# Graph attention on one core: source rows added as transposes, score rows from two row groups, edge one-hots built on ScalarE

**Profile.** The page is one execution under the profiler, slowest core; times in us unless marked ns, Lnnn a source line. Parts: engine busy times, 40 slices in busy tenths (PEclk is TensorE's granted clock), DMA queues, the critical chain, the costliest instruction groups (busy, mean ns, idle before and its releaser), DMA issues.

```text
span 1820.3 us, 27573 instructions
## 1 busy us (share of the span) xinstructions
PE 1643.6 (90%) x8989; PEld 1162.4 (64%) x9033; DVE 1310.6 (72%) x3739; ACT 440.5 (24%) x760; POOL 466.1 (26%) x466
## 2 busy tenths in 40 slices
PE   3948999999999999997879999998999999999997
PEld 2625666666666666664467877776667676676764
DVE  6655887787787788885637768677777676776864
ACT  0104444444444444441221121111010000000000
POOL 0028666666766666640000000000000000000000
PEclk9979999999999999998899999998999999999999
DMA  5024333333333333322210000132122111101131
GB/s 183 0 77 113 103 104 100 102 101 103 96 92 101 102 99 105 105 72 106 80 47 26 13 26 13 72 112 106 52 93 77 52 55 69 48 30 52 39 108 43
DMA packets 51846, 140.09 MB, mean 77 GB/s; under 512 B 14492, under 2 KB 18076, under 8 KB 51808
## 3 DMA queue, kind: packets, MB, share of 16 engines
q1 hardware_dynamic: 30688, 75.95, 12.3%
q0 software_dynamic: 21120, 63.66, 12.1%
HBM read 127.22 MB, written 12.35 MB: 77 GB/s over the span
## 4 chain that ended last, share of the span: by engine, by line
PE 47%; DVE 2%; PEld 1%; issue 1%; ACT 1%; DVEq 0%; PEldq 0%; DMA 0%; ACTq 0%; SPq 0%
PE ps L1468 14%; PE ps L1450 14%; PE ps L1413 11%; PE ps L1435 3%; PE ps L1385 2%; PE ps L1459 1%; PE ps L1422 1%; DVE arena L1164 1%; DVE arena L1172 1%; PEld ps L1450 1%; PE ps L1394 0%; PEld ps L1435 0%; ACT arena L615 0%; DVE xs L1030 0%; DVE xs L1190 0%
## 5 line engine op out<-in xcount | busy, mean ns | idle before, releaser
L508 POOL DMA_INDIRECT slot<-xl_rows,arena x176 | 205.2, 1166 | 51.1 <-issue 46.8
L1450 PE MATMUL ps<-arena,slot 128*128 (+1 forms) x960 | 212.7, 383 | 2.9 <-ACT arena L666 2.9
L1468 PE MATMUL ps<-slot,arena 128*128 128x512 f32 x480 | 210.1, 596 | 5.6 <-DVE arena L1184 3.2
L508 POOL DMA_INDIRECT arena<-xl_rows,arena x176 | 201.9, 1147 | 49.7 <-issue 45.2
L575 ACT ACTIVATE arena<-ps 128x512 bf16<-128x512 f32 x352 | 181.6, 604 | 126.8 <-PE ps L1316 126.8
L1450 PEld LDWEIGHTS ps<-arena,slot 128*128 128x128 f32 x960 | 183.4, 192 | 28.6 <-issue 3.7
L1334 PE MATMUL ps<-arena 128*128 128x260 f32 x704 | 180.9, 400 | 19.7 <-DVE arena L949 19.7
L1164 DVE SCALAR_TENSOR_TENSOR arena<-arena 128x128 f32<-128x128 f32 x640 | 171.5, 345 | 12.2 <-DMA arena<-comp_rows 8.3
L1334 PEld LDWEIGHTS ps<-arena 128*128 128x128 f32 x704 | 130.7, 195 | 60.2 <-DVE arena L949 41.5
L1468 PEld LDWEIGHTS ps<-slot,arena 128*128 128x128 f32 x480 | 91.7, 191 | 115.4 <-issue 111.3
L1172 DVE SCALAR_TENSOR_TENSOR arena<-arena 128x128 f32<-128x128 f32 x480 | 136.8, 347 | 8.9
(11 more groups left out here) (241 smaller groups left out, 2355.6 us busy)
## 6 DMA issues: line engine op xcount, KB each, us to landing
arena<-comp_rows SPq DMA_DIRECT2D x40, 576.5 KB, 3.7
arena<-in_dst SPq DMA_DIRECT2D x44, 512.0 KB, 4.2
slot<-in_down_t POOLq DMA_DIRECT2D x3, 2048.0 KB, 8.7
slot<-in_up POOLq DMA_DIRECT2D x3, 2048.0 KB, 8.2
comp_rows<-arena SPq DMA_DIRECT2D x10, 576.5 KB, 2.9
xs<-in_x SPq DMA_DIRECT2D x4, 1024.0 KB, 10.6
out<-xs SPq DMA_DIRECT2D x4, 1024.0 KB
arena<-xl_rows,arena POOLq DMA_INDIRECT x176
```

What stands on the lines that cost most here:

```text
L508: pool.indirect_dma_start(gath[u][:, t, :], None, xl_dram[:, :], bass.IndirectOffsetOnAxis(ap=idx[u][:, t:t + 1], axis=0)).then_inc(g_in[u ...
L1450: last = pe.matmul(banks(6, 2)[:, j * GT:(j + 1) * GT], dn_s[q][:, k, j * P:(j + 1) * P], hg[:, k, :], start=(k == 0), stop=(k == KD - 1))
L1468: last = pe.matmul(banks(2 + 2 * i + n), v_t[:, b, i * P:(i + 1) * P], up_s[q][:, b, n * 512:(n + 1) * 512], start=(b == 0), stop=(b == EB ...
```

**Starting point.**

| what | value |
|---|---|
| median of 3 runs | 1824.2 us (1816.87 to 1824.93) |
| profiled execution | 1822.24 us, span 1820.3 us |
| mean granted TensorE clock | 0.975 of full |
| busy share PE / DVE / ACT / POOL | 90% / 72% / 24% / 26% |
| visits | 44 (one destination load each) |
| one visit, start of the source matmuls to that of the next | 405.21 to 421.13 us |
| ACT, mean of one: 128x32 / 128x512 / 128x1024 | 260 / 604 / 1017 ns |

**Task.**

```python
msg = xl[src] + xr[dst]                       # per edge, 4 heads x 64
act = where(msg > 0, msg, 0.2 * msg)
e = einsum('ehd,hd->eh', act, att)            # one score per edge and head
m = segment_max(e, dst)
p = exp(e - m[dst])
denom = segment_sum(p, dst)
out = segment_sum(p / denom[dst] * xl[src], dst) @ W_up
```

**Patch.** Three edits. The source rows are added into PSUM by matmuls flagged as transposes rather than by plain float32 matmuls with the identity. A score row is spread from a group of 32 partitions instead of all 128, and matmuls from two such groups follow each other in turn into two banks; the rows are laid out anew, and `pe_sums` of the visit before is cut in three pieces between them (before: two). The one-hots of the edges leave VectorE (`is_equal`): ScalarE builds them as relu(1 - |node - destination|) with eight Abs instructions, a drain and one Relu over 1024 columns, ahead of the relu of the messages.

```diff
@@ -89,6 +89,7 @@
         meanvar = sb("meanvar", [P, NT, 2])
         nrm = sb("nrm", [P, 4, NT])
         pace_act = sb("pace_act", [P, 1])
+        one_act = sb("one_act", [P, 1])
         pace_dve = sb("pace_dve", [P, 1])
         pace_pool = sb("pace_pool", [P, 2 * U], I32)
         zero_pool = sb("zero_pool", [P, 1], I32)
@@ -278,6 +279,9 @@
         g_in = [[sem(f"g_in_{u}a"), sem(f"g_in_{u}b")] for u in range(U)]
         g_free = [sem("g_free_a"), sem("g_free_b")]
         ohd_ready = sem("ohd_ready")
+        dcol_ready = sem("dcol_ready")
+        ohe_free = sem("ohe_free")
+        ohe_ready = sem("ohe_ready")
         mw_ready = sem("mw_ready")
         msg_ps = [sem("msg_ps_a"), sem("msg_ps_b")]
         relu_ready = [sem("relu_ready_a"), sem("relu_ready_b")]
@@ -475,6 +479,7 @@
             pool.memset(xs[:, NT - 1, :], 0.0).then_inc(x_pad0, 1)
             pool.memset(keys_s[:], 0.0).then_inc(keys_zero, 1)
             pool.memset(zero_pool[:], 0)
+            pool.memset(one_act[:], 1.0)
             pool.memset(att_b, 0.0).then_inc(attb_zero, 1)
             pool.memset(ident[:], 0.0).then_inc(const_ready, 1)
             pool.memset(ident_b[:], 0.0).then_inc(const_ready, 1)
@@ -571,8 +576,10 @@
                 act.activation(e_row, ps[:, 4, 0:WJ], ACT.Copy).then_inc(e_copied, 1)
                 act.wait_ge(fold_done, v + 1)
                 for k in range(2 * HEADS):
+                    i, j = k // NJ, k % NJ
+                    rows = score_r[:, j // 2, :].rearrange("p (h f n) -> p h f n", h=HEADS, f=2)[:, 2 * i:2 * i + 2, j % 2, :]
                     act.wait_ge(bc_ps, 8 * v + k + 1)
-                    act.activation(score_r[:, k // HEADS, (k % HEADS) * HT * P:(k % HEADS + 1) * HT * P], banks(ROW_BANK[k % 3]), ACT.Copy)\
+                    act.activation(rows, banks(ROW_BANK[k % 3]).rearrange("p (h n) -> p h n", h=2), ACT.Copy)\
                         .then_inc(bc_copied, 1)
 
             def act_factor(v):
@@ -583,12 +590,23 @@
                 act.wait_ge(z_ready, v + 1)
                 act.activation(wgt.rearrange("p t (h s) -> p (t h) s", s=SLOT)[:, :, HD], z_e, ACT.Exp).then_inc(p_ready, 1)
 
+
+            def act_edge_hots(par, v):
+                act.wait_ge(dcol_ready, v + 1)
+                act.wait_ge(ohe_free, v + 1)
+                for t in range(T):
+                    act.activation(oh_e[par][:, t, :], iota_row[:], ACT.Abs, bias=dcol_c[par][:, t:t + 1])
+                act.drain()
+                act.activation(oh_e[par], oh_e[par], ACT.Relu, scale=-1.0, bias=one_act[:]).then_inc(ohe_ready, 1)
+
             def act_front(at, after):
+                act_edge_hots(at.par, at.v)
                 act_relu(at.v, 0)
                 act_relu(at.v, 1)
                 act_scores(at.v)
 
             def act_both(at, before, after):
+                act_edge_hots(at.par, at.v)
                 act_relu(at.v, 0)
                 act_factor(before.v)
                 act_relu(at.v, 1)
@@ -900,6 +918,7 @@
                 dve.sem_inc(s, 1)
             for s in (idx_free, *g_free):
                 dve.sem_inc(s, U)
+            dve.sem_inc(ohe_free, 2)
             phase(dve, 1)
 
             def dve_one_hots(at):
@@ -910,7 +929,8 @@
                 dve.tensor_scalar(oh_d[par], drow, win_node[:, bass.ds(w, 1)], None, ALU.is_equal)
                 dve.tensor_scalar(xr_w[par].rearrange("p s n -> p (s n)"), xr3[:, bass.ds(w, 1), :, :].rearrange("p o s n -> p (o s n)"),
                                   1.0, None, ALU.mult).then_inc(ohd_ready, 1)
-                dve.tensor_scalar(dcol_c[par], dcol[:, bass.ds(c, T)], win_base[:, bass.ds(w, 1)], None, ALU.subtract)
+                dve.tensor_scalar(dcol_c[par], dcol[:, bass.ds(c, T)], win_base[:, bass.ds(w, 1)], -1.0, ALU.subtract, ALU.mult)\
+                    .then_inc(dcol_ready, 1)
                 dve.drain()
                 dve.sem_inc(drow_free, 1)
 
@@ -955,11 +975,11 @@
                 dve.tensor_scalar(mask, oh_d[par], -1.0, BIG, ALU.add, ALU.mult)
 
             def dve_mask_rows(v):
-                for b in range(2):
-                    dve.wait_ge(bc_copied, 8 * v + HEADS * (b + 1))
-                    rows = score_r[:, b, :].rearrange("p (h n) -> p h n", h=HEADS)
-                    dve.tensor_tensor(rows, rows, mask[:, b * HT * P:(b + 1) * HT * P].rearrange("p (h n) -> p h n", h=1)
-                                      .broadcast_to((P, HEADS, HT * P)), ALU.add)
+                for i in range(2):
+                    dve.wait_ge(bc_copied, 8 * v + HEADS * (i + 1))
+                    rows = score_r.rearrange("p b (h n) -> p b h n", h=HEADS)[:, :, 2 * i:2 * i + 2, :]
+                    dve.tensor_tensor(rows, rows, mask.rearrange("p (b h n) -> p b h n", b=2, h=1)
+                                      .broadcast_to((P, 2, 2, HT * P)), ALU.add)
 
             def dve_sums(at):
                 v, w = at.v, at.w
@@ -968,17 +988,13 @@
                 dve.tensor_tensor(av, av, m_s.rearrange("p (h o) -> p h o", o=1).broadcast_to((P, HEADS, SLOT)), ALU.mult)
                 dve.drain()
                 dve.wait_ge(sc_ps, v + 1)
+                dve.sem_inc(ohe_free, 1)
                 dve.tensor_tensor(av, av, ps[:, 7, 0:HEADS * SLOT].rearrange("p (h s) -> p h s", h=HEADS), ALU.add)
                 dve.drain()
-
-            def dve_edge_hots(par):
-                for t in range(T):
-                    last = dve.tensor_scalar(oh_e[par][:, t, :], iota_row[:], dcol_c[par][:, t:t + 1], None, ALU.is_equal)
 
             def dve_front(at, after):
                 dve_one_hots(at)
                 dve_mask(at.par, at.v)
-                dve_edge_hots(at.par)
                 dve_one_hots(after)
 
             def dve_both(at, before, after):
@@ -1281,7 +1296,7 @@
                 for k in range(KH):
                     for t in range(HT):
                         last = pe.matmul(ps[:, 2 * b + k, t * P:(t + 1) * P], gath[at.u][:, b * HT + t, k * P:(k + 1) * P], ident[:],
-                                         start=False, stop=(t == HT - 1), skip_group_check=True)
+                                         start=False, stop=(t == HT - 1), is_transpose=True, skip_group_check=True)
                 last.then_inc(msg_ps[b], 1)
 
             def pe_linear(u, v):
@@ -1303,19 +1318,23 @@
                                          start=False, stop=(k == KH - 1), skip_group_check=True)
                 last.then_inc(e_ps, 1)
 
-            def pe_score_rows(v, first=0, end=2 * HEADS):
-                for k in range(first, end):
-                    b, h = k // HEADS, k % HEADS
-                    if k == 0:
+
+
+            def pe_score_rows(v, first=0, end=HEADS):
+                for n in range(first, end):
+                    if n == 0:
                         pe.wait_ge(e_copied, v + 1)
-                    if k >= 3:
-                        pe.wait_ge(bc_copied, 8 * v + k - 2)
-                    o = banks(ROW_BANK[k % 3])
-                    for i in range(2):
-                        row = JP * (2 * b + i) + h
-                        last = pe.matmul(o[:, i * WJ:(i + 1) * WJ], ident_b[:, row:row + 1].broadcast_to((P, P)), e_row_b,
-                                         start=(i == 0), stop=(i == 1), skip_group_check=True)
-                    last.then_inc(bc_ps, 1)
+                    else:
+                        pe.wait_ge(bc_copied, 8 * v + 2 * n - 1)
+                    for f in range(2):
+                        for k in (2 * n, 2 * n + 1):
+                            i, j = k // NJ, k % NJ
+                            rows, row = slice(JP * j, JP * (j + 1)), JP * j + 2 * i + f
+                            last = pe.matmul(banks(ROW_BANK[k % 3])[:, f * WJ:(f + 1) * WJ],
+                                             ident_b[rows, row:row + 1].broadcast_to((JP, P)), e_row_b[rows, :],
+                                             start=(f == 0), stop=(f == 1), skip_group_check=True)
+                            if f == 1:
+                                last.then_inc(bc_ps, 1)
 
             def pe_exponents(par, v):
                 pe.wait_ge(mw_ready, v + 1)
@@ -1328,11 +1347,14 @@
                                      start=False, stop=(t == T - 1), skip_group_check=True)
                 last.then_inc(z_ps, 1)
 
-            def pe_sums(par, v, b):
-                pe.wait_ge(wg_ready[b], v + 1)
-                for t in range(b * HT, (b + 1) * HT):
+            def pe_sums(par, v, first, end):
+                for t in range(first, end):
+                    if t == 0:
+                        pe.wait_ge(ohe_ready, v + 1)
+                    if t % HT == 0:
+                        pe.wait_ge(wg_ready[t // HT], v + 1)
                     last = pe.matmul(ps[:, 7, 0:SUMS], oh_e[par][:, t, :], wgt[:, t, :], start=(t == 0), stop=(t == T - 1))
-                if b == 1:
+                if end == T:
                     last.then_inc(sc_ps, 1)
 
```

(14 more changed lines are left out.)

**Estimate beforehand.** VectorE's chain bounds a visit at 15.9 us; once shortened, TensorE does: 10.24 us, two halves of sums at 1.93, rows 0.82, less some 0.2, is 14.7 us. Over 44 visits 53 us less: 1772 us, range 1745 to 1806.

**After the run.** New time over old: 1.0459, so slower.

The changed kernel takes 1905.66 us (median of 4 runs, 1903.24 to 1910.81) against 1824.29 us: ratio 1.0459, 95% interval 1.0425 to 1.0494. It is slower by 81 us.

The account below looks back on a forecast made before the run.

Parts of the forecast that it names:

- VectorE's chain sets the pace of a visit, and shortened, the round closes through TensorE: Within a visit: VectorE's chain sets 15.9 us; with it shorter, TensorE closes the round at 14.7 us.
- The shorter sources give TensorE idle time ahead of the maxima: Source matmuls before the wait for the maxima: 2.1 us instead of 3.73, the saving mostly becoming TensorE idle time.
- The new order of the rows ahead of the sums was costed as instructions: Ahead of the last sums: twelve row matmuls cost as much as six, 0.82 us, less some 0.2 us of overlap.
- 10.24 us from the addition of the sums to the copied scores: From adding the last sums, through row masking, maxima, exponents and scores, to ScalarE's finished copy of the scores: 10.24 us.
- About 4.5 us from there round to the addition, 14.7 us a visit: After the copied scores: two halves of the sums at 1.93 us and row matmuls at 0.82, less some 0.2 us.
- 15.9 us a visit before, so 1.2 us less in each and 53 us in all: Whole visit: 15.9 us falls to 14.7 us, 1.2 us less, over 44 visits 53 us.
- ScalarE's added work has about 1 us of slack: ScalarE's edge one-hots, after its last row copy: 3 to 3.5 us in all, with about 1 us of slack expected.
- 1.65 us off VectorE's round: VectorE's round up to the next addition: moving the edge one-hots away takes 1.65 us off it.
- The warned-of way to a slower kernel: ScalarE instructions cost twice, relus late, scores 1.9 us later: visit 16.5 us, kernel about 1850 us; slower given 0.10.

**Why the prediction was wrong.**

The prediction was 1772 us, faster; the kernel took 1905.66 us, 4.6% slower than before.

**The main cause: TensorE's clock falls in nearly every visit (42 of 43, before 4), because the change leaves TensorE idle.** In one visit that was followed through, with source matmuls at 1.91 us instead of 3.73, TensorE waits 1.8 us for VectorE's maxima. With the score rows put ahead of the sums, it also waits 0.78 us for ScalarE's copy of the scores. Behind these waits the granted clock goes from 1.00 to 0.50, and the first four sums take 3.5 us instead of 2.0, on the path that VectorE waits for. Over the visits the clock is 0.86, against 0.99 before. The proof is the run in which nothing was taken away and twelve useless matmuls were put into the waits: the clock is 0.97 and falls in 11 visits, the first sums take 2.03 us, and the kernel takes 1834.85 instead of 1905.66 us. The two sources of idle time weigh about the same. Plain sources alone give 35 us back (1870.68 us), the sums ahead of the rows alone 33 us (1872.85 us), both together 72 us (1833.39 us); that all of the 33 us comes by way of the clock isn't shown.

Step by step:

- *VectorE's chain sets the pace of a visit, and shortened, the round closes through TensorE.* Right. VectorE now waits for the sums in every visit, 85.1 us in 31 visits of the changed kernel, where it hardly did before (2.8 us, in 3 of 35). With the useless matmuls in the waits it still does, 32.7 us in 34.
- *The shorter sources give TensorE idle time ahead of the maxima.* Right, 1.8 us of it. **The step that failed is the price: idle time was put at nothing.** Alone in the kernel before, the transposes cost 1.7% (1850.84 us, interval of the ratio 1.0121 to 1.0219). The trace of the kernel before already held the price: in one visit of the stretch that the prediction read from, the first sums took 3.40 us from 428.34 us on, rather than 2.03, and the visit 17.20 us. An estimate from that, 17.20 less the 15.80 us of a visit without a fall, in 43 visits, is 60 us, more than the whole gain that was forecast.
- *The new order of the rows ahead of the sums was costed as instructions.* It was also a wait: the sums had covered the copy of the scores, and the 0.78 us that came into the open were not in the sum.
- *10.24 us from the addition of the sums to the copied scores.* Right: at full clock, with the waits filled by useless matmuls, 443.83 to 454.09 us is 10.26.
- *About 4.5 us from there round to the addition, 14.7 us a visit.* Mis-sized: 5.4 us at full clock, 15.6 us in a short visit. Four row matmuls from two groups of partitions take 0.32 us, three times, before the sums that follow them start, not the 0.22 us of a full overlap, half of what four from all partitions took before. Two sums by themselves take 1.08 us until the next rows, more than half of the 1.96 us of four. And about 0.2 us passes between the copy and the first rows and between the last sums and the addition, which the sum left out.
- *15.9 us a visit before, so 1.2 us less in each and 53 us in all.* The 15.9 us was one visit; the mean without a fall is 15.80 us, and nearly half of the visits take about 15.52. Visits without a fall take 15.91 us in the changed kernel with the useless matmuls, 15.68 with plain sources and the sums first. So even without the clock the change was worth at most 0.12 us a visit in these runs, about 5 us, not 53.
- *ScalarE's added work has about 1 us of slack; doubled, it would make the kernel slow.* Its 2.44 and 1.15 us are 3.6 us, close to the 3 to 3.5 expected. They make the first relu wait until 420.05 us, behind all sixteen transposes rather than the first eight, about 1 us late. That costs nothing: the second relu waits for the maxima until 422.43. The warned-of way to a slower kernel (whose 16.5 us should read 16.6, 14.7 and 1.9) isn't what happened.
- *1.65 us off VectorE's round.* Not quite: the one-hot of the next destinations now starts after 1.25 to 1.4 us in which VectorE waited for nothing that the profile shows, where no such time stood before it. It looks as if the 1.65 us had hidden that time; this was not tested. It cost nothing here, as VectorE waits for the sums afterwards.

What stays open: neither the one-hots on ScalarE nor the rows from two groups were run by themselves, so that their own gain at full clock isn't measured; why the clock fell in those 4 visits of the kernel before isn't known; and the clock did not stay at full in the two best runs (falls in 10 and 11 of 43 visits), which is part of what keeps them at 1833 and 1835 us.

**What to carry to other kernels.**

Before work is taken from TensorE, see whether the time becomes a wait, and whether heavy matmuls on the critical path follow that wait: if they do, the saving can be paid back, and more, at half the clock. Look in the trace of before for a stretch in which the clock has already fallen: it gives the price. The sign is a group of matmuls whose shape did not change and whose mean did (400 to 525 ns), beside a lower digit in the clock row; the test is to put useless matmuls into the wait and see whether the kernel becomes faster. When instructions are put in another order, list which waits they covered, not only how long they take.

**What the runs showed of the hardware.**

The clock fell within a visit of 17 us and came back within the same visit, in 42 of 43 visits of the changed kernel: in the one that was followed through it was at 0.50 in the stretch of the first sums and at 1.00 on both sides. In the 4.9 us before that fall TensorE had worked 1.85 us in two pieces, and its longest pause was 1.8 us. In the kernel before, a fall came in the first sums, those from 428.34 us on, behind pauses of 0.28, 0.46 and 0.33 us, while the visit ahead of it had pauses of 0.33, 0.46 and 0.33 us in the same places and ran at full clock throughout. So the length of the pauses doesn't tell alone.

Float32 transposes by TensorE took 1.91 us for sixteen against 3.73 us for the plain matmuls with the identity. The Trainium skill, page "TensorE: Matmul & The Clock Gate", section "Part 4: PE-mode transpose", says that work in this mode does not count as busy for the clock in the same way. No run here shows that: transposes with 1.83 us of idle matmuls behind them (1866.50 us) and plain sources (1870.68 us) have the same clock, 0.91, and falls in the same number of visits, 27 of 43.

Two matmuls from different groups of 32 partitions overlapped only in part: four of 256 columns took 0.32 us from their start to that of the sums behind them, where six from all 128 partitions took 0.66 us before, 0.44 us for four. The same page, section "Why this matters for your kernels", has such matmuls run concurrently; the measured gain here is 1.4 times, for pairs whose two results are in different banks.
